# Gathering each edge block once through tables of slots, with ScalarE multiplying four of sixteen items

## What was changed

The rows of a block are gathered once, into one of 48 slots used in turn, in 98 steps of 8 blocks (784 gathers in a pass). A table made once tells the slot of each item, a second how many steps have to have landed before a step of items may begin, a third how many items must have been summed before a step of blocks may overwrite its slots. GpSimd, TensorE, ScalarE and VectorE read these tables into registers, and every use of a row takes its address from one. GpSimd itself waits, in the middle of each step, until the step before has landed, and reports that to the others. In the attention passes VectorE multiplies one item at a time, 12 of 16; ScalarE multiplies the other four, in four activations each (one for each head), after it has filled in the weights of the superstep, and then picks the logit columns of the next superstep in 16 activations. The logits' sum reads those picked columns and no longer the rows. The slots are freed by sums in all passes. The preparation turns the source indices by seven transpositions, where it put them in item order by matmuls.

```diff
...
+BSTEPS = -(-KT // (2 * HALF)) * 2
+RB = 6 * HALF
...
+BY_ACT = (3, 7, 11, 15)
...
+                ch.link(dve.tensor_scalar(wrap[:], net.part[0:17, 0:1], 1.0, float(RB), ALU.add, ALU.mult))
+                dve.tensor_scalar(past[:], k_all[0:17, :], wrap[:], None, ALU.is_ge).then_inc(root, 1)
...
+                ch.link(dve.tensor_copy(need_i[:], k_all[0:1, HALF - 1::HALF]))
+                ch.mark(dve.tensor_scalar(need_i[:], need_i[:], 3, None, ALU.arith_shift_right))
+                ch.link(dve.tensor_scalar(last_i[:], last_i[:], 7, None, ALU.arith_shift_right))
+                ch.mark(dve.tensor_copy(need_f[:], need_i[:]))
+                ch.link(dve.tensor_copy(last_t[:], last_i[:]))
+                ch.mark(dve.tensor_scalar(net.need_of[:], need_f[:], 1.0, None, ALU.add))
+                ch.link(dve.scalar_tensor_tensor(out=last_t[:], in0=iota_i[0:1, 0:BSTEPS], scalar=float(HALF),
+                                                 in1=last_t[:], op0=ALU.mult, op1=ALU.add))
+                ch.mark(dve.tensor_scalar(net.free_of[:], last_t[:], float(HALF - RB), 1.0, ALU.add, ALU.max))
+                dve.wait_ge(ringed, 1)
+                for s in range(2):
+                    ch.link(dve.scalar_tensor_tensor(out=slot_f[:, s * IC:(s + 1) * IC], in0=bank[4 + s][0:1, 0:IC],
+                                                     scalar=-float(RB), in1=k_all[0:1, s * IC:(s + 1) * IC],
+                                                     op0=ALU.mult, op1=ALU.add))
+                ch.link(dve.tensor_copy(net.slot_of[:], slot_f[:]))
...
-    net.src_of = sb("src_of", [P, NIP], I32)
+    net.src_col = sb("src_col", [P, KP], I32)
+    net.slot_of = sb("slot_of", [1, NIP], I32)
+    net.need_of = sb("need_of", [1, STEPS], I32)
+    net.free_of = sb("free_of", [1, BSTEPS], I32)
...
+def gather_blocks(pool, net, table, slots, index, gathered, indexed, go, landed, freed):
+    def row(s, j):
+        pool.indirect_dma_start(slots[:, s * HALF + j, :], None, table,
+                                bass.IndirectOffsetOnAxis(ap=index[:, s, j:j + 1], axis=0)).then_inc(gathered[s], 16)
+    def step(q, s, turn, first=False):
+        if not first:
+            pool.wait_ge(freed, pool.value_load(net.free_of[0:1, bass.ds(q, 1)], min_val=1, max_val=NIP))
+            pool.sem_inc(go, 1)
+        pool.wait_ge(indexed, q + 1)
+        pool.sem_inc(go, 1)
+        for j in range(HALF // 2):
+            row(s, j)
+        if not (first and s == 0):
+            pool.wait_ge(gathered[(s - 1) % 6], (turn if s else turn - 1) * P + P)
+            pool.sem_inc(landed, 1)
+        for j in range(HALF // 2, HALF):
+            row(s, j)
+    for s in range(6):
+        step(s, s, 0, first=True)
+    with pool.Fori(1, BSTEPS // 6) as i:
+        for s in range(6):
+            step(i * 6 + s, s, i)
+    for s in range(2):
+        step(BSTEPS - 2 + s, s, BSTEPS // 6)
+    pool.wait_ge(gathered[1], (BSTEPS // 6) * P + P)
+    pool.sem_inc(landed, 1)
...
+        index = st.sb("index", [P, 6, HALF], I32)
+        rows, onehot = st.sb("rows", [P, RB, width]), st.sb("onehot", [P, DEPTH, HALF, P])
...
-                gather_rows(pool, table, rows, net.src_of, index, gathered, indexed, go, summed,
-                            lambda q: (q - DEPTH + 1) * HALF, own_index=False)
+                gather_blocks(pool, net, table, rows, index, gathered, indexed, go, landed, summed)
...
                 def sum_up(q, s, turn, fresh=False):
-                    pe.wait_ge(gathered[s], turn * P + P)
+                    pe.load(slot, net.slot_of[0:1, bass.ds(q * HALF, HALF)])
+                    pe.wait_ge(landed, pe.value_load(net.need_of[0:1, bass.ds(q, 1)], min_val=1, max_val=BSTEPS))
+                    pe.sem_inc(reached, 1)
...
-                        pe.matmul(sums[j % 4][:, 0:width], onehot[:, s, j, :], rows[:, s, j, :],
+                        at = pe.snap(slot[j], min_val=0, max_val=RB - 1) * width
+                        pe.matmul(sums[j % 4][:, 0:width], onehot[:, s, j, :], flat_rows[:, bass.ds(at, width)],
                                   start=True, stop=True).then_inc(summed, 1)
...
-        rows = net.x[:, 0:RING * SUP * GW].rearrange("p (s j w) -> p s j w", s=RING, j=SUP)
+        flat_rows = net.x[:, 0:RB * GW]
+        rows = flat_rows.rearrange("p (n w) -> p n w", w=GW)
...
-                def gather(q, s, first=False):
-                    if not first:
-                        pool.wait_ge(ready, (q - 2 * RING + 1) * (HALF // 2))
-                    pool.wait_ge(indexed, q + 1)
-                    pool.sem_inc(go, 1)
-                    for j in range(HALF):
-                        pool.indirect_dma_start(rows[:, s // 2, s % 2 * HALF + j, :], None, table,
-                                                bass.IndirectOffsetOnAxis(ap=index[:, s, j:j + 1], axis=0))\
-                            .then_inc(gathered[s], 16)
-
-                for s in range(2 * RING):
-                    gather(s, s, first=True)
-                with pool.Fori(1, turns) as i:
-                    for s in range(2 * RING):
-                        gather(i * (2 * RING) + s, s)
-                for s in range(2):
-                    gather(turns * 2 * RING + s, s)
+                gather_blocks(pool, net, table, rows, index, gathered, indexed, go, landed, summed)
...
-                def multiply(b, s, m):
-
-                    pair, in_half = slice(2 * m, 2 * m + 2), slice(2 * m % HALF, 2 * m % HALF + 2)
-                    half = msg[:, (2 * s + m // 4) % RING, in_half, 0:D]
-                    dve.tensor_tensor(half.rearrange("p j (h f) -> p j h f", f=HID),
-                                      rows[:, s, pair, 0:D].rearrange("p j (h f) -> p j h f", f=HID),
-                                      over(weight[:, pair, :], HID), ALU.mult).then_inc(ready, 1)
+                def multiply(b, s, k):
+                    row = flat_rows[:, bass.ds(dve.snap(slot[k % HALF], min_val=0, max_val=RB - 1) * GW, D)]
+                    out = msg[:, (2 * s + k // HALF) % RING, k % HALF, 0:D]
+                    dve.tensor_tensor(out.rearrange("p (h f) -> p h f", f=HID), row.rearrange("p (h f) -> p h f", f=HID),
+                                      over(weight[:, k, :], HID), ALU.mult).then_inc(ready, 1)
+                def load_slots(b, u):
+                    dve.load(slot, net.slot_of[0:1, bass.ds(b * SUP + u * HALF, HALF)])
...
-                    ch.mark(dve.tensor_tensor(lg[:, 0, 0:SUP, :], rows[:, s, :, D:GW],
+                    ch.mark(dve.tensor_tensor(lg[:, 0, 0:SUP, :], cols[:].rearrange("p h k -> p k h"),
...
+                    load_slots(b, 0)
                     multiply(b, s, 0)
+                    multiply(b, s, 1)
                     if not first:
                         add(b - 1, 14)
-                    multiply(b, s, 1)
+                    multiply(b, s, 2)
                     if not first:
                         add(b - 1, 15)
                     dve.load(tile[0:8], net.t_of[0:1, bass.ds(b * SUP, 8)])
@@ -1677,7 +1749,8 @@
                     else:
                         fade_sums(b)
                     dve.load(tile[8:16], net.t_of[0:1, bass.ds(b * SUP + 8, 8)])
-                    multiply(b, s, 2)
+                    multiply(b, s, 4)
+                    multiply(b, s, 5)
...
+                slot = [act.alloc_register(f"{name}_a{j}") for j in range(HALF)]
                 def number(q, s, turn):
-                    index_step(act, net.src_of, index, gathered, indexed, q, s, turn)
+                    index_step(act, net.src_col, index, gathered, indexed, q, s, turn)

                 def pick(b, s, turn):

+                    act.wait_ge(landed, act.value_load(net.need_of[0:1, bass.ds(b * 2 + 1, 1)], min_val=1,
+                                                       max_val=BSTEPS))
+                    act.sem_inc(reached, 1)
                     for u in range(2):
-                        act.wait_ge(gathered[2 * s + u], turn * P + P)
-                    act.activation(cols[:].rearrange("p h k -> p k h"), rows[:, s, :, D:GW], ACT.Copy)\
-                        .then_inc(picked, 1)
+                        act.load(slot, net.slot_of[0:1, bass.ds(b * SUP + u * HALF, HALF)])
+                        for j in range(HALF):
+                            at = act.snap(slot[j], min_val=0, max_val=RB - 1) * GW + D
+                            last = act.activation(cols[:, :, u * HALF + j], flat_rows[:, bass.ds(at, HEADS)], ACT.Copy)
+                    last.then_inc(picked, 1)
...
+                def multiply_too(b, s):
+                    for u in range(2):
+                        act.load(slot, net.slot_of[0:1, bass.ds(b * SUP + u * HALF, HALF)])
+                        for k in BY_ACT[2 * u:2 * u + 2]:
+                            at = act.snap(slot[k % HALF], min_val=0, max_val=RB - 1) * GW
+                            for h in range(HEADS):
```

(113 more changed lines are left out.)

22 lines of the change are left out of this document (11 added, 11 removed).

## What the kernel has to compute

```python
# graph convolution, widths 128 and 64
agg = segment_sum(h[src] * norm[:, None], dst, num_segments=N)

# attention layer: 4 heads of 64, with a loop edge at each node
e = leaky_relu(al_s[src] + al_d[dst], 0.2)
emax = segment_max(e, dst, num_segments=num_nodes)
ee = exp(e - emax[dst])
denom = segment_sum(ee, dst, num_segments=num_nodes)
alpha = ee / (denom[dst] + 1e-16)
out = segment_sum(alpha[:, :, None] * h[src], dst, num_segments=num_nodes)
```

## Where the time went without the edit

| what | value |
|---|---|
| median of three runs | 7,848.49 us (7,840.12 to 7,849.81) |
| profiled execution, its own time | 7,848.53 us |
| span of its profile | 7,845.9 us |
| granted clock of TensorE, mean | 0.739 |
| busy: PE, DVE, ACT, POOL | 64%, 51%, 15%, 56% |
| two convolution passes: gathers, busy | 1,664, 1,574.0 us |
| three attention passes: gathers, busy | 2,496, 2,375.7 us |
| 1,430 to 2,470 us (second convolution pass): POOL, DVE, ACT busy | 779.99, 183.92, 20.84 us |
| 4,300 to 5,340 us (second attention pass): POOL, DVE, ACT busy | 787.55, 764.28, 92.26 us |

### One profiled run, no edit

The page is one execution under the profiler, slowest core; times in us unless marked ns, Lnnn a source line. Parts: engine busy times, 40 slices in busy tenths (PEclk is TensorE's granted clock), DMA queues, the critical chain, the costliest instruction groups (busy, mean ns, idle before and its releaser), DMA issues. The chain is left out here.

```text
span 7845.9 us, 105393 instructions
## 1 busy us (share of the span) xinstructions
PE 5030.0 (64%) x21871; PEld 3584.3 (46%) x21873; DVE 3963.9 (51%) x11254; ACT 1173.2 (15%) x3527; POOL 4408.9 (56%) x4638
## 2 busy tenths in 40 slices
PE   2454554433334896777774778775677774489996
PEld 2444444433333554444443444443444442477875
DVE  9533333211114214777776677777577776811012
ACT  5111111000000221000003000003000002222221
POOL 9277777577774002777771777772677773022221
PEclk9766666555556787777777777777778776599998
DMA  0334343222221003656663565563565664155656
GB/s 9 105 131 133 129 133 120 76 77 80 77 80 38 8 0 126 190 182 191 189 187 104 181 190 185 186 189 96 185 190 184 188 190 141 38 164 172 181 171 198
DMA packets 613008, 1058.18 MB, mean 135 GB/s; under 512 B 195797, under 2 KB 364956, under 8 KB 612764
## 3 DMA queue, kind: packets, MB, share of 16 engines
q1 hardware_dynamic: 422592, 605.82, 23.3%
q0 software_dynamic: 183808, 443.70, 19.9%
q10 hardware_dynamic: 6364, 6.40, 0.2%
HBM read 913.69 MB, written 140.93 MB: 134 GB/s over the span
## 5 line engine op out<-in xcount | busy, mean ns | idle before, releaser
L1493 POOL DMA_INDIRECT x<-gat_rows,gat_pass_index x2496 | 2375.7, 952 | 830.3 <-issue 726.9
L1905 PE MATMUL gat_pass_sum<-gat_pass_msg,gat_pass_onehot 128*128 128x264 f32 x4992 | 2050.5, 534 | 525.3 <-DVE gat_pass_msg L1563 351.6
L535 POOL DMA_INDIRECT gcn_pass_rows<-gcn_rows,gcn_pass_index x1664 | 1574.0, 946 | 651.0 <-issue 457.1
L1905 PEld LDWEIGHTS gat_pass_sum<-gat_pass_msg,gat_pass_onehot 128*128 128x128 f32 x4992 | 1020.6, 241 | 1157.5 <-DVE acc L1552 620.1
L699 PE MATMUL gcn_pass_sum<-gcn_pass_rows,gcn_pass_onehot 128*128 128x128 f32 (+1 forms) x3328 | 767.8, 425 | 1204.4 <-DMA gcn_pass_rows<-gcn_rows,gcn_pass_index 1204.4
L699 PEld LDWEIGHTS gcn_pass_sum<-gcn_pass_rows,gcn_pass_onehot 128*128 128x128 f32 x3328 | 722.2, 329 | 1251.7 <-issue 1138.6
L656 DVE TENSOR_TENSOR acc<-acc,gcn_pass_sum 128x128 f32 (+1 forms) x1664 | 423.5, 255 | 1540.2 <-PE gcn_pass_sum L699 1356.6
L1552 DVE TENSOR_TENSOR acc<-acc,gat_pass_sum 128x264 f32 x2496 | 1049.1, 420 | 185.0 <-issue 123.2
L1563 DVE TENSOR_TENSOR gat_pass_msg<-x,gat_pass_weight 128x512 f32<-128x512 f32 x1248 | 838.9, 672 | 61.9 <-issue 61.7
L2448 DVE TENSOR_SCALAR moe_xe<-moe_x,moe_scale,moe_shift 128x256 f32<-128x256 f32 x112 | 55.7, 539 | 794.9 <-DMA moe_w<-in_L_ffn_W_dram 784.3
L2395 POOL DMA_INDIRECT slot_rows<-moe_y,moe_target x112 | 110.1, 983 | 596.2 <-DVEq L2458 577.4
(11 more groups left out here) (394 smaller groups left out, 5604.0 us busy)
## 6 DMA issues: line engine op xcount, KB each, us to landing
gat_pass_onehot<-hot SPq DMA_DIRECT2D x156, 1024.0 KB
moe_w<-in_L_ffn_W_dram SPq DMA_DIRECT2D x112, 1024.0 KB
gat_pass_hot_t<-hot_t SPq DMA_DIRECT2D x156, 512.0 KB
hot<-gcn_pass_onehot SPq DMA_DIRECT2D x104, 512.0 KB, 3.4
gcn_pass_onehot<-hot SPq DMA_DIRECT2D x104, 512.0 KB
x<-gat_rows,gat_pass_index POOLq DMA_INDIRECT x2496
gcn_pass_rows<-gcn_rows,gcn_pass_index POOLq DMA_INDIRECT x1664
hot_t<-gcn_pass_turned_sb SPq DMA_DIRECT2D x104, 256.0 KB, 2.1
```

What stands on the lines that cost most here:

```text
L535: pool.indirect_dma_start(slots[:, h, j, :], None, table, bass.IndirectOffsetOnAxis(ap=index[:, h, j:j + 1], axis=0))\
L1493: pool.indirect_dma_start(rows[:, s // 2, s % 2 * HALF + j, :], None, table, bass.IndirectOffsetOnAxis(ap=index[:, s, j:j + 1], axis=0))\
L1905: pe.matmul(sums[k % 4][:, 0:MW], onehot[:, s, k, :], msg[:, (2 * s + k // HALF) % RING, k % HALF, :], start=True, stop=True).then_inc(sum ...
```

## Expected

GpSimd was taken to set the pace in all five edge passes. Two convolution passes gain 110 us together, the attention passes' gain is given back by a 20.0 us compute loop: 7,740 us, range 7,580 to 7,950.

## Timing with the edit

Change in run time: +2.8%.

The change made the kernel slower: 8,060.65 us, median of four runs (8,048.91 to 8,069.74), against 7,844.31 us before, a ratio of 1.0275 (95% interval 1.0257 to 1.0293). The forecast was 7,740 us, faster.

A forecast was written before the change was run, and what follows sets the result against it.

The forecast's parts named there:

- Pace set by GpSimd before: All five edge passes before the change: GpSimd sets the pace, one gather costing 1.25 us, a pass of 832 1,040 us.
- Convolution passes, 2 x 55 us gained by 48 fewer gathers each: Two graph-convolution passes: they follow GpSimd alone; 60 us less each, minus 5 us for new waits, 110 us gained.
- The new register load and the two waits in GpSimd's queue: GpSimd, each pass: register load, wait for freed slots and wait for earlier rows mostly hide behind running gathers; 5 us lost.
- Compute loop of an attention superstep, 20.0 us with the transposition of the logit columns 8.4 us into it: Attention passes: new ScalarE work moves the transposition from 6.9 to 8.4 us, so the loop grows from 18.5 to about 20.0 us.
- ScalarE's 16 scaled copies: Attention superstep, between fill and transposition: 16 copies about 0.22 us apart, 3.5 us in all.
- its 16 picks: Attention superstep, ScalarE before the transposition: 16 small picks for the next superstep at 0.12 us, 1.9 us in all.
- Five register loads: Attention superstep, ScalarE between fill and transposition: five register loads of 0.4 us, 2.0 us in all.
- That every attention superstep would be like that: Attention passes: compute loop of about 20.0 us gives back what GpSimd gains at 18.9 us per superstep, so no net gain.
- The way to a slower kernel that was named, 0.3 us for each of ScalarE's 32 new instructions and 8,390 us: Attention passes: at 0.3 us each the transposition comes 5.7 us later, a superstep takes 24.2 us; chance of slower 0.31.

## Afterwards

### Why the prediction was wrong

The forecast was 7,740 us, between 7,580 and 7,950; measured were 8,060.65 us for 7,844.31 us, 216 us slower and on the other side. The main cause is two waits in the attention passes, neither in the forecast. ScalarE's index copies, which stand before the exponential in its queue, wait for gathers near the end of each pass; and VectorE stands still after the branch back to the top of its loop, in every third superstep. With the first taken away and the second cut from fifteen times a pass to three, and all the rest of the change kept, the kernel took 7,803.03 us, 257.6 us less than with the change as it is and 0.9948 of the kernel before (0.9931 to 0.9964).

- **Pace set by GpSimd before: held.** Gathers cost 1.25 us each in all five passes, and an attention superstep averaged 20.2 us; sixteen gathers are 20.0 us.
- **Convolution passes, 2 x 55 us gained by 48 fewer gathers each: held.** They went from 1,035 to 975 or 976 us each, 119 us together for the 110 forecast. The new register load and the two waits in GpSimd's queue cost nothing there that can be seen, where the forecast took 5 us off for them: 640 gathers in 800 us before and after.
- **Compute loop of an attention superstep, 20.0 us with the transposition of the logit columns 8.4 us into it: held, its terms by luck.** Undisturbed supersteps take 19.5 to 20.6 us, the one shown 20.2 us with the transposition at 8.4 us. ScalarE's 16 scaled copies took 3.92 us (forecast 3.5) and its 16 picks two times 1.08 us (forecast 1.9 in all, at 0.12 us each, a number that no row had shown). Five register loads had been put at 2.0 us; the gaps among these instructions were 0.40, 0.24 and 0.57 us. The misses made up for each other.
- **That every attention superstep would be like that: failed.** The three passes were to take as long as before, 52 undisturbed supersteps of 20.0 us each, and waits behind an index copy or a branch were put at nothing. The passes took 1,174.2, 1,126.2 and 1,096.3 us for some 1,030, because two kinds of superstep are not undisturbed.
- **First wait: the indices run ahead of the slots.** ScalarE writes the gather indices of two steps per superstep, but the items now use up only 1.88 steps of gathers per superstep (784 gathers for 832 places), so its lead over the sums grows along the pass. An index copy reuses its buffer six steps on and so waits until the gather six steps back has landed; that gather waits for its slots, and those for sums. From superstep 41 on the wait ends too late: ScalarE stands up to 20 us in its two index copies, in front of the exponential, a ring of waits through ScalarE, GpSimd and TensorE, and the superstep takes about 28 us for 20 (24.4 to 30.6). It stops at superstep 47, where the last index step has been written. When the indices were written one superstep later from superstep 33 on, the waits for gathers fell from 481.9 us over the three passes to 0.2 us and the kernel took 7,948.01 us, 112.6 us less. The diff shows the two rates and the unchanged lead of two supersteps; the forecast asked of the gathers only whether they are fast enough, and not who has to stay in step with them.
- **Second wait: VectorE's branch.** In every third superstep VectorE does nothing for about 3 us after the branch (2.7 to 4.3), and in the first pass for another 4 to 5 us soon after. With four times the supersteps in a turn, every twelfth superstep was long and no longer every third, and the kernel took 7,965.43 us, 95.2 us less. In each of the 45 stops at a branch a transfer of 8 KB of instructions ends, and VectorE's next instruction starts 1.0 to 1.5 us after it: the stop is a wait for code. The wait was in the trace before the change, too, with such a transfer in each of its 30 stops, and free there. In the first and third attention pass before VectorE stood some 3 us at each branch, in the second, where the same loop is another copy of the code, 0.3 us, and all three took 1,029 to 1,031 us. The two timelines of VectorE in the kernel before, at a branch of the first pass and at one of the second:

```profile
3506.61 0.20 DVE L1657 TENSOR_SCALAR gat_pass_diff<-gat_pass_diff 128x68 f32<-128x68 f32 x1
3510.45 0.43 DVE L1552 TENSOR_TENSOR acc<-acc,gat_pass_sum 128x264 f32 x1 [3.64 <-issue]
...
4599.69 0.20 DVE L1657 TENSOR_SCALAR gat_pass_diff<-gat_pass_diff 128x68 f32<-128x68 f32 x1
4600.41 0.43 DVE L1552 TENSOR_TENSOR acc<-acc,gat_pass_sum 128x264 f32 x1 [0.53 <-issue]
```

  While GpSimd set the pace, a superstep with the wait (21 us) was followed by shorter ones (18 us), and the mean stayed at sixteen gathers. With the compute loop at 20 us and the gathers at 18.9 us nothing is left to take it up. The trace counts 352 instructions of VectorE in a turn before and 412 after, and after the change all three passes pay.
- **The way to a slower kernel that was named, 0.3 us for each of ScalarE's 32 new instructions and 8,390 us, is not what happened.** Copies came 0.245 us apart and picks 0.135 us. With the indices written later, the loop four times as long and the multiplies put back on VectorE besides, the kernel took 7,829.16 us, 26 us more than with them on ScalarE.
- **What the two waits leave of the miss.** The kernel without the first and with a fifth of the second is still 63 us above the forecast. Its attention passes are 57 us longer than before the change, some 52 us of that in the nine supersteps with a branch. Outside the five passes it takes about 20 us more than the kernel before (2,705.8 for 2,685.5 us by the profiles), for which the forecast had no term.

What stays open: why only the first pass has a second stop behind the branch. A transfer of instructions ends in each of its 15 second stops, too, 1.4 to 1.8 us before VectorE goes on. With the loop four times as long every pass had one, of 2.4 to 4.8 us; with VectorE multiplying all items in that loop the first pass had none and the other two had one of 4 to 5 us. That suggests that it hangs on how the code lies, but no run here moved the code alone.

### What to carry to other kernels

When one engine's work is cut while it sets the pace, list the waits that its pace had covered, above all those called "issue" in which an engine waits for nothing shown, and price them again at the new pace. Where two counters that ran in step come to advance at different rates (blocks and items here), follow every buffer that is numbered by one and freed by the other to the end of the pass, and keep its wait out of a queue in which something urgent stands behind. An undisturbed superstep prices a loop body; the pass is priced by its longest ones.

### What the runs showed of the hardware

A branch back to the top of a long loop can cost as much as seven of VectorE's multiplies: 3 us in one copy of the loop and 0.3 us in another copy of the same code. The trace counts transfers of instructions, and they go with it. The queues of transfers in the kernel before (packets, MB, share of 16 engines), from 3,400 to 4,000 us in the first attention pass:

```profile
q0 software_dynamic: 22897, 63.53, 37.0%
q1 hardware_dynamic: 20160, 49.16, 23.3%
q14 instruction: 50, 0.41, 0.2%
```

and from 4,500 to 5,100 us in the second, where the branch took 0.3 us:

```profile
q0 software_dynamic: 22992, 63.80, 37.1%
q1 hardware_dynamic: 20042, 48.68, 22.9%
```

Some five packets of 8 KB per turn of the loop in the first, for all engines together, and none in the second. The kernel after shows 46 in that second stretch:

```profile
q14 instruction: 46, 0.38, 0.2%
```

and in the two stops shown for it in the first pass, 3502.2 to 3505.4 us and 3506.3 to 3511.1 us, one each:

```profile
q14 instruction: 1, 0.01, 2.1%
q14 instruction: 1, 0.01, 0.6%
```

The Trainium skill, "Advanced Engine Details and Errata", section "ISA Cache", puts the memory for an engine's instructions at 32 KB outside TensorE, in only two lines of 256 instructions. A loop of 352 or 412 instructions would then, as an estimate, stay in it only if it touches no third line. The packets and the 0.3 us of the second pass before agree with a loop that either fits or is loaded again at every turn; the size of the lines no run here shows.

A gather's own time on GpSimd hardly depended on how wide its rows are: 946 ns for rows of 128 or 64 floats and 952 ns for 260, with 0.30 us between two. Loads of eight registers took 0.6 us in VectorE's queue, and the row behind one stood 0.4 to 0.6 us.
